# Beginning of an AdaLN, linear-attention and mixture-of-experts kernel reordered

## The edit

- The two modulation products now have `silu` broadcast to 128 columns, so each writes 128 equal columns and not one.
- The bias rows are spread by two products of 256 columns, into two banks: layer 0's at the old place, layer 1's behind the Gram products.
- The column product `g_col` moves from in front of the first keys to behind them; ScalarE normalises `zn` ahead of the modulation copies and copies layer 0's biases after `shift_g`.
- In layer 0 the weights ahead of layer 1 are made in front of M, `gq` behind M; the scores `s` and `gs` come ahead of the next keys.
- On ScalarE's DMA queue `bcol_sb` is issued first and `bias_rows` after it. The broadcast of the biases comes in three parts: layers 2 and 3 ahead of layer 2's weights, 4 to 7 behind layer 3's, 8 to 11 behind layer 6's.

```diff
--- before.py
+++ after.py
@@ -57,7 +57,8 @@
     WKV, WP_ROWS = slice(P, 3 * P), slice(4 * P, 5 * P)
     LOW_BY_DVE, LOW_BY_POOL = (1, 3, 5, 7), (0, 2, 4, 6)
     HEAD = P // N_HEAD
-    BIAS_PARTS = (slice(ROWS_ON_PE, L // 2), slice(L // 2, L))
+    BIAS_PART = 4
+    BIAS_PARTS = (slice(ROWS_ON_PE, BIAS_PART), slice(BIAS_PART, 2 * BIAS_PART), slice(2 * BIAS_PART, L))
     FIRST, SECOND, BOTH = slice(0, P), slice(P, 2 * P), slice(0, 2 * P)
 
     with ExitStack() as ctx:
@@ -74,8 +75,8 @@
         bank = ctx.enter_context(nc.psum_tensor("bank", [P, 8, 512], F32))
         t_bank, u_bank, k_bank, gv_bank, q_bank, gq_bank, m_bank, spare_bank = (bank[:, i, :] for i in range(8))
         s_bank, gs_bank = q_bank, gq_bank
-        bias_bank = spare_bank
-        mod1_bank, g_col_bank = gq_bank[:, 2 * P:2 * P + 2], gq_bank[:, 2 * P + 2:2 * P + 3]
+        bias_banks = (q_bank, spare_bank)
+        mod1_bank, g_col_bank = gq_bank[:, 0:2 * P], gq_bank[:, 2 * P:2 * P + 1]
         centred_gram_bank, g_bank = u_bank, m_bank
         a_bank, mod2_bank = k_bank, gq_bank[:, 2 * P:2 * P + 2]
         z_act_bank, z_dve_bank = bank[:, 0, :], bank[:, 1, :]
@@ -86,7 +87,7 @@
 
         def ahead_bank(layer):
 
-            return gv_bank if layer == 1 else spare_bank
+            return t_bank if layer == 1 else spare_bank
 
         def lost(layer):
             return spare_bank[:, 2 * P + 2 + layer:2 * P + 3 + layer]
@@ -178,7 +179,7 @@
             out_ready""".split()
         S = {n: sem(n) for n in names}
         w_in = [sem(f"w_in{layer}") for layer in range(L)]
-        bkv_in = [sem(f"bkv_in{part}") for part in range(2)]
+        bkv_in = [sem(f"bkv_in{part}") for part in range(3)]
         w1_in = [sem(f"w1_in{e}") for e in range(E)]
         block = ctx.enter_context(nc.Block())
 
@@ -195,16 +196,18 @@
             sp.dma_start(x_sb[:], x.rearrange("(p t) c -> p t c", p=P)).then_inc(S["x_in"], 16)
             load_layer(0)
             load_layer(1)
+            load_biases(0)
             load_layer(2)
-            load_biases(0)
-            for layer in range(3, L):
+            load_layer(3)
+            load_biases(1)
+            for layer in range(4, L):
                 load_layer(layer)
                 if layer == 5:
                     sp.dma_start(b1_sel_sb[:], b1_sel).then_inc(S["b1_sel_in"], 16)
                 if layer >= 5:
                     sp.dma_start(w1_sb[:, layer - 5, :], w1_t[:, layer - 5, :]).then_inc(w1_in[layer - 5], 16)
                 if layer == 6:
-                    load_biases(1)
+                    load_biases(2)
                 if layer == 8:
                     sp.dma_start(wmod_sb[:], wmod_rest).then_inc(S["wmod_in"], 16)
             sp.dma_start(w1_sb[:, E - 1, :], w1_t[:, E - 1, :]).then_inc(w1_in[E - 1], 16)
@@ -353,11 +356,16 @@
             keep_warm(WARM_UP)
             pe.wait_ge(S["silu_ready"], 1)
             pe.wait_ge(S["c_mod_in"], 16)
-            for half, cols in enumerate((FIRST, SECOND)):
-                last = mm(mod1_bank[:, half:half + 1], wmod_first[:, cols], silu[:])
+            for cols in (FIRST, SECOND):
+                last = mm(mod1_bank[:, cols], wmod_first[:, cols], silu[:].broadcast_to([P, P]))
             last.then_inc(S["mod1_mm"], 1)
+
+            def spread_biases(layer):
+                mm(bias_banks[layer][:, BOTH], inv_c[:],
+                   bias_rows[:, layer * 2 * P:(layer + 1) * 2 * P]).then_inc(S["bias_spread"], 1)
+
             pe.wait_ge(S["bias_rows_in"], 16)
-            mm(bias_bank, inv_c[:], bias_rows[:]).then_inc(S["bias_spread"], 1)
+            spread_biases(0)
 
 
             pe.wait_ge(S["consts_built"], 3)
@@ -369,10 +377,7 @@
                 pe.wait_ge(S["zn_ready"], t + 1)
                 last = mm(centred_gram_bank[:, FIRST], zn[:, t, :], w[:, t, :], start=(t == 0), stop=(t == NT - 1))
             last.then_inc(S["gram_mm"], 1)
-            pe.wait_ge(S["mod1_ready"], 2)
-            for t in range(NT):
-                last = mm(g_col_bank, w[:, t, :], full[:, 0:1], start=(t == 0), stop=(t == NT - 1))
-            last.then_inc(S["g_col_mm"], 1)
+            spread_biases(1)
 
             def weights_ahead(layer):
 
@@ -388,13 +393,17 @@
             pe.wait_ge(S["t_ready"], 1)
             pe.wait_ge(w_in[0], 16)
             mm(k_bank[:, FIRST], tu[:, FIRST], w_sb[:, 0, WK]).then_inc(S["k_done"], 1)
+            pe.wait_ge(S["mod1_ready"], 2)
+            for t in range(NT):
+                last = mm(g_col_bank, w[:, t, :], full[:, 0:1], start=(t == 0), stop=(t == NT - 1))
+            last.then_inc(S["g_col_mm"], 1)
 
 
             pe.wait_ge(S["u_ready"], 1)
             mm(gv_bank[:, FIRST], tu[:, SECOND], w_sb[:, 0, WV]).then_inc(S["gv_done"], 1)
+            pe.wait_ge(S["bias_spread_ready"], 1)
             mm(q_bank[:, FIRST], w_sb[:, 0, WQ], tu[:, FIRST]).then_inc(S["q_done"], 1)
-            pe.wait_ge(S["g_col_ready"], 1)
-            mm(gq_bank[:, FIRST], w_sb[:, 0, WQ], tu[:, SECOND]).then_inc(S["gq_done"], 1)
+            weights_ahead(1)
 
             def slot(n):
                 return unit_slots[:, n % SLOTS]
@@ -415,12 +424,14 @@
                 mm(m_bank[:, FIRST], k[:], gv[:]).then_inc(S["m_done"], 1)
 
                 if layer == 0:
+                    pe.wait_ge(S["g_col_ready"], 1)
+                    mm(gq_bank[:, FIRST], w_sb[:, 0, WQ], tu[:, SECOND]).then_inc(S["gq_done"], 1)
                     pe.wait_ge(S["ident_built"], 1)
+                    pe.wait_ge(S["ahead_ready"], 1)
                     for dst, part in ((t_bank, FIRST), (u_bank, SECOND)):
                         mm(dst[:, FIRST], ident, tu[:, part], stop=False).then_inc(S["seeded"], 1)
-                    weights_ahead(1)
-                pe.wait_ge(S["t_ready"], layer + 2)
-                if layer > 0:
+                else:
+                    pe.wait_ge(S["t_ready"], layer + 2)
                     mm(q_bank[:, FIRST], wl[:, WQ], tu[:, FIRST]).then_inc(S["q_done"], 1)
                 if 0 < layer < LAST:
                     pe.wait_ge(S["u_ready"], layer + 2)
@@ -429,11 +440,13 @@
                 def next_gv():
                     mm(gv_bank[:, FIRST], tu[:, SECOND], w_sb[:, layer + 1, WV], stop=False)
 
-                if layer < LAST:
+                def next_k():
                     pe.wait_ge(w_in[layer + 1], 16)
                     mm(k_bank[:, FIRST], tu[:, FIRST], w_sb[:, layer + 1, WK], stop=False)
-                    if layer > 0:
-                        next_gv()
+
+                if 0 < layer < LAST:
+                    next_k()
+                    next_gv()
 
                 pe.wait_ge(S["q_ready"], layer + 1)
                 pe.wait_ge(S["m_ready"], layer + 1)
@@ -442,16 +455,16 @@
                     pe.wait_ge(S["gq_ready"], layer + 1)
                     mm(gs_bank[:, FIRST], m[:], gq[:]).then_inc(S["gs_done"], 1)
 
-                if layer + 2 <= LAST:
-                    if layer == 0:
-                        pe.wait_ge(S["bias_spread_ready"], 2)
-                    else:
-                        pe.wait_ge(S["bq_ready"], 2 * (layer + 1))
-                    weights_ahead(layer + 2)
                 if layer == 0:
-                    pe.wait_ge(S["ahead_ready"], 1)
+                    pe.wait_ge(S["t_ready"], 2)
+                    next_k()
+                    pe.wait_ge(S["bias_spread_ready"], 2)
+                    weights_ahead(2)
                     pe.wait_ge(S["u_ready"], 2)
                     next_gv()
+                elif layer + 2 <= LAST:
+                    pe.wait_ge(S["bq_ready"], 2 * (layer + 1))
+                    weights_ahead(layer + 2)
                 if layer == LAST - 1:
 
                     pe.wait_ge(S["bq_ready"], 2 * LAST)
@@ -576,10 +589,10 @@
         def _(act):
 
             act.dma_start(c_mod_sb[:], c_mod).then_inc(S["c_mod_in"], 16)
+            act.dma_start(bcol_sb[:], b_cols).then_inc(S["bcol_in"], 16)
             act.wait_ge(S["bias_rows_zeroed"], 1)
             act.dma_start(bias_rows[0:1, :], b_kv[0:ROWS_ON_PE].rearrange("(o l) c -> o (l c)", o=1)
                           ).then_inc(S["bias_rows_in"], 16)
-            act.dma_start(bcol_sb[:], b_cols).then_inc(S["bcol_in"], 16)
             act.wait_ge(S["consts_built"], 2)
             nc.scalar.activation(sig_c[:], neg_half[:, 0:1], ACT.Sigmoid).then_inc(S["table_loaded"], 1)
             act.wait_ge(S["c_mod_in"], 16)
@@ -589,29 +602,30 @@
             nc.scalar.activation(silu[:], c_sb, ACT.Copy, scale=sig_c[:]).then_inc(S["silu_ready"], 1)
 
             def copy_biases(layer):
-                nc.scalar.activation(bkv_sb[:, layer, :], bias_bank[:, layer * 2 * P:(layer + 1) * 2 * P],
+                nc.scalar.activation(bkv_sb[:, layer, :], bias_banks[layer][:, BOTH],
                                      ACT.Copy).then_inc(S["bias_spread_ready"], 1)
 
             act.wait_ge(S["ident_built"], 1)
```

(25 more changed lines are left out.)

## The program it belongs to

```python
mod = (silu(c) @ wmod).reshape(8, 6, 1, 128)
sa, ca, ga, sb, cb, gb = mod[:, 0], ..., mod[:, 5]
ga, gb = (sign(g) * maximum(abs(g), 0.25) for g in (ga, gb))
h = layernorm(x) * (1 + ca) + sa            # x: (8, 256, 128)
for i in range(12):                         # linear attention, no softmax
    q, k, v = split(h @ Wqkv[i].T + bqkv[i])        # 16 heads of 8
    att = einsum('bhqd,bhkd->bhqk', q, k) / sqrt(8)
    h = einsum('bhqk,bhkd->bhqd', att, v) @ Wproj[i].T + bproj[i] + h
x = x + ga * h
h = layernorm(x) * (1 + cb) + sb
x = x + gb * mixture(h)                     # 8 experts, the best 2 of each token
```

## Where the time went without the edit

| | us |
|---|---|
| time, median of 3 | 74.35 |
| time of the profiled execution | 74.1 |
| its span on the profiled core, the slowest | 72.4 |
| busy: TensorE, VectorE, ScalarE, GpSimd | 66.7, 42.5, 36.3, 41.5 |
| first modulation product starts | 4.73 |
| product that spreads the bias rows starts | 5.61 |
| first Gram product starts | 7.45 |
| product M of layer 0 starts | 11.06 |
| product M of layer 1 starts | 15.14 |
| issue of the DMA of `bias_rows`, of `bcol_sb` | 1.49, 1.97 |
| first use of `bcol_sb`, which waited for its DMA | 8.29 |

### Its profile

The page is one execution under the profiler, slowest core; times in us unless marked ns, Lnnn a source line. Parts: engine busy times, 40 slices in busy tenths (PEclk is TensorE's granted clock), DMA queues, the critical chain, the costliest instruction groups (busy, mean ns, idle before and its releaser), DMA issues.

```text
span 72.4 us, 1432 instructions; the slowest of 8 cores (70.9 to 72.4 us)
## 1 busy us (share of the span) xinstructions
PE 66.7 (92%) x439; PEld 58.5 (81%) x439; DVE 42.5 (59%) x160; ACT 36.3 (50%) x114; POOL 41.5 (57%) x80
## 2 busy tenths in 40 slices
PE   4999999999999999999999999879889999888860
PEld 4985896999999999999999999758668787465450
DVE  2062047072744668295465959564755996799950
ACT  0756250635284745638374576532132699964500
POOL 6422389407537199659979977000696059998200
PEclk9999999999999999999999999999999999999997
DMA  0988989999999989999740000000000000000002
GB/s 1 219 157 239 205 165 288 309 325 402 299 256 227 277 252 367 361 354 242 169 136 31 0 0 0 0 9 0 0 0 0 5 0 0 0 0 0 0 0 73
DMA packets 5305, 9.71 MB, mean 134 GB/s; under 512 B 929, under 2 KB 1697, under 8 KB 5298
## 3 DMA queue, kind: packets, MB, share of 16 engines
q1 hardware_dynamic: 5008, 9.48, 46.6%
q10 hardware_dynamic: 290, 0.15, 1.0%
HBM read 9.49 MB, written 0.13 MB: 133 GB/s over the span
## 4 chain that ended last, share of the span: by engine, by line
PE 76%; DVE 9%; ACT 7%; issue 3%; POOL 1%; DVEq 0%; POOLq 0%
PE bank L345 74%; ACT bank L691 4%; ACT sig L684 3%; DVE gm L901 2%; DVE bank L907 2%; DVE x_bo L967 1%; POOL rstd L235 1%; PE bank L527 1%; DVE x L864 1%; PE bank L564 1%; ACT z L674 1%; DVE stats L867 1%; DVE gv L809 0%; DVE out_sb L980 0%; DVE q L836 0%
## 5 line engine op out<-in xcount | busy, mean ns | idle before, releaser
L746 DVE SCALAR_TENSOR_TENSOR k<-bkv_sb,bank 128x128 f32<-128x128 f32 x12 | 3.5, 288 | 12.5 <-PE bank L345 12.5
L295 POOL TENSOR_SCALAR gq_bias<-one_g,bq_left 128x128 f32<-128x128 f32 x9 | 5.4, 602 | 8.9 <-ACT bq_left_mean L627 8.9
L637 ACT ACTIVATE s<-bank 128x128 f32<-128x128 f32 x12 | 3.3, 278 | 11.7 <-PE bank L345 11.7
L901 DVE SCALAR_TENSOR_TENSOR gm<-bank,kept,sig 128x256 f32<-128x256 f32 x16 | 7.1, 478 | 1.2 <-ACT sig L684 1.1
L298 POOL TENSOR_SCALAR u_bias<-one_g,beta 128x128 f32<-128x128 f32 x10 | 7.8, 783 | 0.0
L345 PE MATMUL bank<-w_sb,tu 128*128 128x128 f32 x48 | 7.7, 279 | 0.0
L345 PE MATMUL bank<-w_hi,h_hi 128*128 128x512 f32 x16 | 6.6, 415 | 0.8 <-DVE bank L907 0.7
L684 ACT ACTIVATE sig<-bank 128x256 f32<-128x256 f32 x16 | 6.0, 383 | 2.7 <-PE bank L345 2.5
L339 POOL TENSOR_TENSOR acc<-acc,gm 128x256 f32<-128x256 f32 x10 | 7.0, 737 | 0.3 <-DVE gm L901 0.3
L345 PE MATMUL bank<-tu,w_sb 128*128 128x128 f32 x46 | 7.1, 275 | 0.0
L345 PEld LDWEIGHTS bank<-w_sb,tu 128*128 128x128 f32 x48 | 6.5, 193 | 0.5 <-DVE tu L762 0.4
(11 more groups left out here) (168 smaller groups left out, 176.8 us busy)
## 6 DMA issues: line engine op xcount, KB each, us to landing
w_sb<-w_layer SPq DMA_DIRECT2D x12, 320.0 KB, 12.4
w_sb<-w_t SPq DMA_DIRECT2D x8, 256.0 KB, 12.4
w_sb<-b_sel SPq DMA_DIRECT2D x1, 1280.0 KB, 12.0
bkv_sb<-b_kv SPq DMA_DIRECT2D x1, 768.0 KB, 11.7
bkv_sb<-b_kv SPq DMA_DIRECT2D x1, 512.0 KB, 10.6
wmod_sb<-wmod_rest SPq DMA_DIRECT2D x1, 256.0 KB, 13.2
c_mod_sb<-c_mod ACTq DMA_DIRECT2D x1, 128.5 KB, 3.3
x_sb<-x SPq DMA_DIRECT2D x1, 128.0 KB, 3.1
```

The lines of the kernel that those rows point to most:

```text
L295: nc.gpsimd.tensor_scalar(gq_bias[:, layer, :], one_g[:], bq_left[:, layer:layer + 1], None, ALU.mult).then_inc(S["gq_bias_ready"], 1)
L637: nc.scalar.activation(s[:], s_bank[:, FIRST], ACT.Copy).then_inc(S["s_ready"], 1)
L746: nc.vector.scalar_tensor_tensor(out=k[:], in0=bkv_sb[:, layer, FIRST], scalar=share, in1=k_bank[:, FIRST], op0=ALU.mult, op1=ALU.add).the ...
L901: nc.vector.scalar_tensor_tensor(out=gm[:, e, t, :], in0=unit_slots[:, n % SLOTS, 0:H], scalar=kept[:, t, e:e + 1], in1=sig[:, n % SLOTS, ...
```

## Expected

TensorE was taken to bound the kernel in the beginning. Gains of 0.9 + 0.85 + 0.5 + 0.2 us, less 0.9 us for the row's wait, gave 1.55 us, so 72.8 us, range 71.5 to 74.4 us.

## Measured

The kernel now needs 0.82% more time.

The changed kernel took 74.85 us (median of 4 runs, 74.81 to 74.91) beside 74.36 us for the kernel before: 1.0082 times, 95% interval 1.0054 to 1.0109. It is slower, by 0.6 us at the ratio.

A forecast was written before the change was run, and what follows sets the result against it.

The forecast's parts named there:

- the price of the row behind the column biases: In front of the Gram products: TensorE waits for the bias row, expected at 6.5 to 7 us; 0.9 us taken off.
- The strongest other way: Row lands about 7.6 us, pause keeps clock slow, Gram products 0.8 us later: 74.9 us; chance of slower by over 0.5% 0.12.
- the spread in two parts: Before the Gram products: half of the 1.84 us bias product moves behind them, so 0.92 us leaves the front.
- the dense modulation products: At the start: cost no more than thin ones, clock rises near 6 us not 9.8, Gram products save 0.85 us.
- the order in layer 0: Between M and the scores: weights ahead (0.60 us) and next keys leave; about 0.5 us of gain should stay.
- the spread of layer 1 and the column product: In front of the values: together cost about what the column product cost before.
- the 0.2 us for smaller moves: Term of the sum, no place given: smaller moves of the change gain 0.2 us.

## Review

### Why the prediction was wrong

**Main cause.** The kernel after the change is slower (74.85 against 74.36 us) because the one row with the biases of layers 0 and 1 is issued behind the column biases on ScalarE's DMA queue, and TensorE needs it in front of the Gram products. With these two loads put back in their old order, and the rest of the change kept, the kernel took 72.63 us, 0.9773 times the kernel before; with the two loads exchanged in the kernel before, and nothing else, it took 75.70 us (1.014 times, interval 1.002 to 1.026). Both directions agree.

**The forecast** was 72.8 us with a range to 74.4 us: 2.45 us gained, 0.9 us lost in waiting for the row. The measured time lies outside.

**The step that failed: the price of the row behind the column biases, put at 0.9 us.** It measured 2.2 us, 74.85 beside 72.63 us. Two things were missed. First, the row was put at 6.5 to 7 us; on the slowest core it came at 7.1 us, after TensorE had stood still for 1.71 us, while five other cores had it without a wait. The forecast's own figure, 6.2 us from issue to landing of the column biases, would give 7.4 us with their issue at 1.24 us, and the sum did not go by it. The time is that of the slowest of eight cores, and each run had one or two such cores. Second, and larger, the wait brought a cost that the sum put at nothing: on that core the granted clock fell to 0.50 from 8.2 to 11.4 us, the slow level of 1.2 GHz, and the same products took longer. From the spread of the row to M of layer 1 it needed 8.96 us, against 7.32 us on a core whose row came a microsecond later, but whose TensorE had been kept at work with six idle products before: 1.64 us for the clock. Set beside the slowest core of the kernel with the row first, the first Gram product began 1.0 us later (7.66 and 6.65 us) and M of layer 1 2.5 us later (16.09 and 13.63 us): 1.0 us came from the wait and the other 1.45 us from the clock (not the full 1.64 us, since the core it is set beside was itself at the slow level until about 7 us). This is one traced core. In the three runs without a trace five of the six slow cores have a mean granted clock too high for such a fall (0.993 to 1.000, against 0.976), and what held them is not shown. The Trainium skill, TensorE: Matmul & The Clock Gate, "What's actually happening", says that the gate follows how busy TensorE has been of late; the trace agrees, with a granted clock of 0.50 behind the stand-still of 1.71 us and of 1.00 behind one of 0.80 us. The Trainium skill, DMA: Bandwidth & Descriptors, "Queues, rings and completion order", states that each DMA engine takes the descriptors of a queue's ring in order; the two exchanges agree with it: the row was late on some cores where it stood behind the column biases, in either kernel, and in time where it stood ahead, but for one core of the three traces that have it ahead.

**The strongest other way** was given as 74.9 us, which is the time that came; that the two agree so closely is in part luck. It had the row at 7.6 us, the Gram products 0.8 us later than before and the clock kept at the slow level by the pause; on the traced core the row came at 7.1 us, the Gram products began 0.2 us later than before, and the clock had risen first and fell afterwards. A clock at the slow level when the row landed, without a recorded fall, was traced once, with the two loads exchanged in the kernel before: a stand-still of 1.40 us, products at 0.43 us each up to 10.28 us, and the latest M of layer 1 of that run, 16.40 us. So this way may have been the right one on other cores. It was given too small a chance: before the change the column biases landed 5.9 to 7.7 us after their issue on the eight cores, and the forecast used the 6.2 us of one.

**Right for the first Gram product only: the spread in two parts, put at 0.9 us.** Half of the 1.84 us in front of the Gram products was to go. On cores without a wait the first half took 0.81 to 0.85 us at the slow level and 0.43 us at the fast one. But the second half, and now the weights ahead of layer 1 too, come before M of layer 0. With thin modulation products and the row first, a core that stayed at the slow level began its Gram products at 6.43 us and M of layer 0 at 11.34 us; in the kernel before, a core whose spread began at the same 5.44 us began them at 7.28 us and M at 10.79 us.

**Right in kind, under-sized: the dense modulation products (`silu` broadcast to 128 columns) bring the fast level forward.** This was put at 0.85 us. With the row issued first all eight cores were at the fast level by 7.1 us; with the products thin again four of eight stayed at the slow level past 8 us, and the time went from 72.63 to 74.13 us. It was worth 1.5 us, the largest gain of the change: the kernel with thin products and the row first took 0.9974 times the kernel before, interval 0.9941 to 1.0008, so that the rest of the change shows no gain without it. The dense products themselves cost 0.1 to 0.2 us: 0.95 to 1.02 us for the two on cores at the slow level, beside 0.78 to 0.88 us for the thin ones.

**Mis-sized: the order in layer 0, put at 0.5 us.** From M of layer 0 to M of layer 1 the profiled core took 4.08 us before and 3.91 us after, 0.17 us less, and that leaves out that the weights ahead of layer 1, 0.43 us, now stand in front of M. The scores do start sooner, 1.33 us behind M and not 1.72 us, but they are followed by the next keys, the weights ahead and the next values, and only then come the products that use them: 2.66 us behind M and not 2.82 us. And the products with the identity now wait for ScalarE's copy of the weights ahead, 0.15 or 0.16 us on all eight cores.

**Right only by the clock: the spread of layer 1 and the column product** in front of the values were to cost what the column product alone had cost. From the end of the Gram products to M it took 1.90 us before and 1.98 us on the fastest core after. But the two are at different levels of the clock: the column product alone took 0.71 us before, at the slow level, and the spread and the column product together 0.43 + 0.36 = 0.79 us after, at the fast one.

Without the wait the sum would have been 74.35 - 2.45 = 71.9 us; the kernel with the row issued first took 72.63 us. On its slowest core the first Gram product began 0.80 us sooner than before (6.65 us), and the four took 1.06 us and not 1.71 us, since the clock rose only at about 7 us there. So M of layer 0 came 1.37 us sooner (9.69 us) where the sum had 0.9 + 0.85 + 0.2 = 1.95 us (the 0.2 us for smaller moves shows in no run), and layer 0 gave 0.14 us where it had 0.5 us. On three other cores the next T waited 0.6 to 0.7 us for the column biases, which is what the old queue order costs.

### What to carry to other kernels

A load that the busiest engine needs first goes first into its DMA queue, even where a load behind it has the longer chain of work after it; of two 2 to 12 KB loads the wrong order cost 2.2 us of 72.6. Size such a wait on the core where the load comes last, not on the profiled one or the median: look at all cores before forecasting. A pause of TensorE in the beginning can cost as much again in the clock, and making a thin product dense, where it costs no time, can bring the fast level forward on the cores that would otherwise miss it.

### What the runs showed of the hardware that was not expected

The same load lands at very different moments on the eight cores of one run: the 12 KB of column biases took 3.6 us from issue to landing on core 0 and 6.5 us on core 2 of the kernel after the change.

A stand-still of 1.71 us was followed by a fall of the clock, and the fall came only 1.1 us after TensorE had started again; the clock then stayed down for 3.2 us of full work. In the kernel before with the two loads exchanged, a stand-still of 1.88 us was followed by a fall 0.2 us after the start. Stand-stills of 0.58 and 0.75 us on two other cores were followed by no fall. How long a pause must be was not tried.

At the start of the kernel the profile's granted clock reads 1.00 while products of 128 columns step at 0.43 us, twice the 0.22 us that they take later; the fall to 0.50 in the middle is recorded. The slow level at the beginning is therefore read from the steps between products, not from the column of the clock. The Trainium skill, TensorE: Matmul & The Clock Gate, "Seeing it yourself", warns that the recorded events of the gate are not always to be trusted; this case agrees, with 1.00 beside the 0.43 us.
